# Attention and mixture of experts in one kernel: weights times values for two key tiles at a time, one mask product per unit

**Profiler page.** One profiled execution on the slowest core, in us unless ns is written; L12 is line 12 of the kernel. 1 busy time (PEld: TensorE's weight loads), 2 busy tenths in 40 slices (PEclk: granted clock), 3 DMA queues, 4 the chain that ended last, 5 costly groups with the idle time before them and its releaser, 6 DMA issues. The chain is left out here.

```text
span 1923.8 us, 37208 instructions
## 1 busy us (share of the span) xinstructions
PE 1785.2 (93%) x13046; PEld 1323.7 (69%) x13046; DVE 1274.3 (66%) x2528; ACT 1107.8 (58%) x2114; POOL 1171.9 (61%) x1435
## 2 busy tenths in 40 slices
PE   2689989999899989998989999999999998999998
PEld 2345555555555555554467888888888888888887
DVE  6788887888878888777446554455454454566566
ACT  5246656666566656664655666666666676333332
POOL 3455547666566775763546777677777786444443
PEclk9699999999999999999889999999999999999999
DMA  1433444444345444444646666666666664555553
GB/s 55 154 115 113 129 135 133 151 157 152 114 141 167 151 133 146 149 132 154 221 164 195 193 212 209 202 201 216 209 196 206 224 219 154 163 147 151 149 155 96
DMA packets 232323, 310.89 MB, mean 162 GB/s; under 512 B 18987, under 2 KB 197301, under 8 KB 225973
## 3 DMA queue, kind: packets, MB, share of 16 engines
q1 hardware_dynamic: 219892, 275.49, 45.2%
q0 software_dynamic: 12288, 33.57, 5.6%
HBM read 210.12 MB, written 98.86 MB: 161 GB/s over the span
## 5 line engine op out<-in xcount | busy, mean ns | idle before, releaser
L650 ACT ACTIVATE pT<-st_ps 128x512 f32<-128x512 f32 x682 | 371.6, 560 | 295.5 <-PE st_ps L1268 249.9
L928 DVE TENSOR_REDUCE mx<-s_ps 128x1 f32<-128x512 f32 (+3 forms) x704 | 430.4, 636 | 119.0 <-PE s_ps L1242 113.5
L1979 PE MATMUL gu<-xc,w_up_h 128*128 128x512 f32 (+1 forms) x1120 | 336.0, 383 | 2.0 <-POOL w_up_l L1646 1.0
L1240 PE MATMUL s_ps<-k_aug,q_aug 97*128 97x512 bf16 (+3 forms) x1024 | 285.2, 312 | 40.5 <-DVE mx L928 30.5
L1839 DVE TENSOR_TENSOR hf<-sil,gu 128x512 f32<-128x512 f32 (+1 forms) x220 | 143.7, 653 | 265.6 <-ACT sil L1744 265.3
L1266 PE MATMUL st_ps<-q_aug,k_aug 99*128 99x512 bf16 (+1 forms) x992 | 269.1, 304 | 14.0 <-ACT pT L650 14.0
L1842 DVE TENSOR_TENSOR hid_l<-hf,hid_h 128x512 fp32r<-128x512 f32 (+1 forms) x220 | 168.7, 767 | 147.6 <-ACT hid_h L1746 147.6
L1746 ACT ACTIVATE hid_h<-hf 128x512 fp32r<-128x512 f32 (+1 forms) x220 | 133.1, 605 | 181.1 <-DVE hf L1839 181.1
L1979 PEld LDWEIGHTS gu<-xc,w_up_h 128*128 128x128 f32 x1120 | 203.6, 188 | 46.3 <-issue 6.2
L1744 ACT ACTIVATE sil<-gu 128x512 f32<-128x512 f32 (+1 forms) x220 | 123.9, 563 | 187.4 <-PE gu L1979 187.3
L1240 PEld LDWEIGHTS s_ps<-k_aug,q_aug 97*128 97x128 bf16 x1024 | 100.8, 99 | 182.3 <-DVE mx L928 111.2
(11 more groups left out here) (260 smaller groups left out, 4068.5 us busy)
## 6 DMA issues: line engine op xcount, KB each, us to landing
early_raw<-in_L_ffn_w_dram SPq DMA_DIRECT2D x60, 512.0 KB, 6.5
w_raw<-in_L_ffn_w_dram SPq DMA_DIRECT2D x57, 512.0 KB, 5.7
part_scr<-parts SPq DMA_DIRECT2D x64, 384.0 KB, 5.3
q_aug<-part_scr SPq DMA_DIRECT2D x192, 128.0 KB
k_aug<-part_scr SPq DMA_DIRECT2D x192, 128.0 KB
early_raw<-expert_rows SPq DMA_DIRECT2D x34, 512.0 KB, 3.9
expert_results<-yo SPq DMA_DIRECT2D x32, 512.0 KB, 3.3
x_sb<-in_L_attn_x_dram SPq DMA_DIRECT2D x16, 512.0 KB, 4.4
```

The source lines that it names most:

```text
L650: fn(pT[:, j % 2, h:h + heads, 0:w], unit_view(column_bank(b, u), heads, w), ACT.Exp).then_inc(exp_done, 1)
L928: vec.tensor_reduce(mx[:, q, h:h + heads], unit_view(s_ps[(NU * b + u) % 3], heads, keys), AX_X, ALU.max).then_inc(s_max, 2)
L1240: mm(v[:, n], q_aug[par][0:ROWS_S, h0 + n, P * q:P * (q + 1)], k_aug[par][0:ROWS_S, h0 + n, 0:keys], start=True, stop=False)
L1979: last = mm(gu[m % 2][:, a, 0:width(n)], w_up[wpar][x][:, a, c, P * m:P * (m + 1)], xc[par][:, y, c, 0:width(n)], start=k == 0, stop=k == ...
```

**Starting point.**

- median of 3 runs (lowest to highest): 1925.93 us (1922.34 to 1926.35)
- profiled execution, its span: 1925.5 us, 1923.8 us
- mean granted TensorE clock: 0.978
- busy share of the span: TensorE, VectorE, ScalarE, GpSimd: 93%, 66%, 58%, 61%
- busy us from 300 to 700 us (attention): TensorE, VectorE, ScalarE: 378.3, 325.2, 260.1
- weights times values (L1279), instructions and busy us, whole span: 2048, 192.3
- mask products of row scores (L1242): 1024, 203.5
- mask products of column scores (L1268): 992, 194.1

**Computes.**

```python
# x: (16, 512, 256); 16 heads of 16 columns; xn = layernorm(x)
Q, K, V = relu(xn @ Wq + bq), relu(xn @ Wk + bk), relu(xn @ Wv + bv)      # split into heads
scores = einsum('bqhd,bkhd->bhqk', Qh, Kh) / sqrt(dh)
scores = where(key_mask == 0, NEG, scores); scores = where(tril == 0, NEG, scores)
attn = softmax(scores, axis=-1) * query_mask
out = einsum('bhqk,bkhd->bqhd', attn, Vh).reshape(B, T, U) + xn
attention = gamma * (out - mean) / sqrt(var + EPS) + beta
# router: top 2 of 8 experts and one shared expert, 256 -> 512 -> 256, silu(x w1) * (x w3) w2
result = x + attention + moe(xn) + shared(xn)
```

**Modification.**

`weigh` is called for two key tiles at a time, two steps after the last unit of the second. The exponentials have one buffer per key tile of their own size. The values of a head take 17 columns (16 and a column of ones) instead of 32; the product still reads 32 columns, so its last 15 are those of the following heads. In the scores the mask product comes first, once for all heads of a unit, with the mask broadcast, and the heads' products are added to it.

```diff
-        v_aug = [sb(f"v_aug{i}", [P, NT, H, 32]) for i in range(2)]
+        v_rows = [sb(f"v_aug{i}", [P, NT * H * (D + 1) + 32 - D - 1]) for i in range(2)]
+        v_aug = [v[:, 0:NT * H * (D + 1)].rearrange("p (t h e) -> p t h e", t=NT, h=H) for v in v_rows]
...
-        pT = sb("pT", [P, 2, GH, S])
+        pT = [sb(f"pT{j}", [P, GH, S - P * j]) for j in range(NT)]
...
-        NPV = GROUPS * NT
+        PAIRS = NT // 2
+        NPV = GROUPS * PAIRS
...
                 if u == first_unit[g, j]:
-                    await_(act, pv_done, NPV * b + NT * g + j - 1)
-                fn(pT[:, j % 2, h:h + heads, 0:w], unit_view(column_bank(b, u), heads, w), ACT.Exp).then_inc(exp_done, 1)
+                    await_(act, pv_done, NPV * b + PAIRS * (g - 1) + j // 2 + 1)
+                fn(pT[j][:, h:h + heads], unit_view(column_bank(b, u), heads, w), ACT.Exp).then_inc(exp_done, 1)
...
# row_scores; column_scores has the same with cmask[:, 1:2] and v[:, :, 0:P]
                 v = unit_view(s_ps[(NU * b + u) % 3], heads, keys)
+                mm(v[:, :, keys - P:keys], identb[:], cmask[:, 0:1].to_broadcast([P, heads, P]), start=True, stop=False,
+                   skip_group_check=True)
                 for n in range(heads):
-                    mm(v[:, n], q_aug[par][0:ROWS_S, h0 + n, P * q:P * (q + 1)], k_aug[par][0:ROWS_S, h0 + n, 0:keys],
-                       start=True, stop=False)
-                    last = mm(v[:, n, keys - P:keys], identb[:], cmask[:, 0], start=False, stop=True)
+                    last = mm(v[:, n], q_aug[par][0:ROWS_S, h0 + n, P * q:P * (q + 1)],
+                              k_aug[par][0:ROWS_S, h0 + n, 0:keys], start=False, stop=n == heads - 1,
+                              skip_group_check=True)
                 last.then_inc(s_scored, 1)
...
-            def weigh(b, par, g, j):
-
-                if (g, j) == (0, 0):
+            def weigh(b, par, g, pair):
+
+                if (g, pair) == (0, 0):
                     await_(pe, vaug_done, b + 1)
-                await_(pe, exp_done, NU * b + last_unit[g, j] + 1)
-                if j == 0:
+                await_(pe, exp_done, NU * b + last_unit[g, 2 * pair + 1] + 1)
+                if pair == 0:
                     await_(pe, ot_copied, GROUPS * b + g)
-                for n in range(GH):
-                    last = mm(oT[32 * n:32 * (n + 1), P * j:S], v_aug[par][:, j, GH * g + n],
-                              pT[:, j % 2, n, 0:S - P * j], start=j == 0, stop=j == NT - 1,
-                              tile_position=(0, 32 * n), skip_group_check=True)
+                for j in (2 * pair, 2 * pair + 1):
+                    for n in range(GH):
+                        at = (D + 1) * (H * j + GH * g + n)
+                        last = mm(oT[32 * n:32 * (n + 1), P * j:S], v_rows[par][:, at:at + 32], pT[j][:, n],
+                                  start=j == 0, stop=j == NT - 1, tile_position=(0, 32 * n), skip_group_check=True)
                 last.then_inc(pv_done, 1)
...
-                    if tail and s < 2:
-                        weigh(i - 1, 1 - par, GROUPS - 1, NT - 2 + s)
+                    if tail and s == 1:
+                        weigh(i - 1, 1 - par, GROUPS - 1, PAIRS - 1)
...
-                            for j in range(NT):
-
-                                if last_unit[g, j] + 2 == s:
-                                    weigh(i, par, g, j)
+                            for pair in range(PAIRS):
+
+                                if last_unit[g, 2 * pair + 1] + 2 == s:
+                                    weigh(i, par, g, pair)
```

More of the change, by code:

```diff
@@ L167, in attention_phase @@
         negT = sb("negT", [2 * HH, 2, S], BF16)
-        pT = sb("pT", [P, 2, GH, S])
+        pT = [sb(f"pT{j}", [P, GH, S - P * j]) for j in range(NT)]
         oTs = sb("oTs", [P, 2, S])
         rsum = sb("rsum", [P, NT, GH])
-        brow, browp, rw_sb = oTs[0:1, 0], oTs[0:1, 1], pT[0:E, 0, 0, 0:C]
+        brow, browp, rw_sb = oTs[0:1, 0], oTs[0:1, 1], pT[0][0:E, 0, 0:C]
         y = sb("y", [P, NT, C])
@@ L648, in exps @@
                 if u == first_unit[g, j]:
-                    await_(act, pv_done, NPV * b + NT * g + j - 1)
-                fn(pT[:, j % 2, h:h + heads, 0:w], unit_view(column_bank(b, u), heads, w), ACT.Exp).then_inc(exp_done, 1)
+                    await_(act, pv_done, NPV * b + PAIRS * (g - 1) + j // 2 + 1)
+                fn(pT[j][:, h:h + heads], unit_view(column_bank(b, u), heads, w), ACT.Exp).then_inc(exp_done, 1)
             def copy_out(b, g):
-                await_(act, pv_done, NPV * b + NT * (g + 1))
+                await_(act, pv_done, NPV * b + PAIRS * (g + 1))
                 await_(act, o_ps, GROUPS * b + g - 1)
@@ L746, in _ @@
             vec.memset(ones[:], 1.0).then_inc(ones_ready, 1)
-            vec.memset(v_aug[0][:, :, :, D + 1:32], 0.0)
-            vec.memset(v_aug[1][:, :, :, D + 1:32], 0.0)
+            vec.memset(v_rows[0][:, NT * H * (D + 1):], 0.0)
+            vec.memset(v_rows[1][:, NT * H * (D + 1):], 0.0)
             vec.memset(v_aug[0][:, :, :, D:D + 1], 1.0)
@@ L1263, in column_scores @@
                 v = unit_view(column_bank(b, u), heads, S - P * j)
+                mm(v[:, :, 0:P], identb[:], cmask[:, 1:2].to_broadcast([P, heads, P]), start=True, stop=False,
+                   skip_group_check=True)
                 for n in range(heads):
                     h = GH * g + h0 + n
-                    mm(v[:, n], k_aug[par][0:ROWS_ST, h, P * j:P * (j + 1)], q_aug[par][0:ROWS_ST, h, P * j:S],
-                       start=True, stop=False)
-                    last = mm(v[:, n, 0:P], identb[:], cmask[:, 1], start=False, stop=True)
+                    last = mm(v[:, n], k_aug[par][0:ROWS_ST, h, P * j:P * (j + 1)], q_aug[par][0:ROWS_ST, h, P * j:S],
+                              start=False, stop=n == heads - 1, skip_group_check=True)
                 last.then_inc(st_scored, 1)
-            def weigh(b, par, g, j):
-                if (g, j) == (0, 0):
+            def weigh(b, par, g, pair):
+                if (g, pair) == (0, 0):
                     await_(pe, vaug_done, b + 1)
-                await_(pe, exp_done, NU * b + last_unit[g, j] + 1)
-                if j == 0:
+                await_(pe, exp_done, NU * b + last_unit[g, 2 * pair + 1] + 1)
+                if pair == 0:
                     await_(pe, ot_copied, GROUPS * b + g)
-                for n in range(GH):
-                    last = mm(oT[32 * n:32 * (n + 1), P * j:S], v_aug[par][:, j, GH * g + n],
-                              pT[:, j % 2, n, 0:S - P * j], start=j == 0, stop=j == NT - 1,
-                              tile_position=(0, 32 * n), skip_group_check=True)
+                for j in (2 * pair, 2 * pair + 1):
[3 more added lines that the diff above has]
+                                  start=j == 0, stop=j == NT - 1, tile_position=(0, 32 * n), skip_group_check=True)
                 last.then_inc(pv_done, 1)
```

**Estimate beforehand.** TensorE was taken to bound most of the attention part. 28 us from fewer entries and 3 us from masks gave up to 31 us, of which 18 were to come through: 1908 us, range 1893 to 1923.

**Effect.** Change in run time: +0.15%.

The changed kernel takes 1928.03 us (median of 42 runs) against 1924.86 us for the kernel before (42 runs): ratio 1.0015, 95% interval 1.0008 to 1.0022. That is slower by about 3 us, or 0.15%: the interval leaves out 1, but in practice nothing came of the change. The prediction had 1908 us.

A forecast was written before the change was run, and what follows sets the result against it.

The forecast's parts named there:

- TensorE bounds most of it: Attention part, about the first half of the run: TensorE, busy 378 of 400 us, was taken to set most of the time.
- 60% of its saving: Of up to 31 us of TensorE time, VectorE and its stalls keep some 40%; 18 us come through.
- ScalarE loses its wait for a freed half of the exponentials, which mostly isn't on the path: ScalarE no longer waits for a freed half of the exponentials' buffer; mostly off the path, no gain in us given.
- The saving of a pair: Weights times values on TensorE: entries to the four-headed form fall from 16 to 8 a batch, 28 us at most.
- The masks: Mask products in the scores: 128 become 88 a batch, columns stay, only instruction overhead goes, 3 us in all.
- The way to the other side: Longer weighing pieces leave VectorE without banks 0.6 us more in 64 groups: 38 us less 31 saved, 1933 us; slower 0.07.

**Why the prediction was wrong.**

In one view, read from one iteration of each trace (us), outside the routing iterations, that is, those in which tokens are assigned to experts (every fourth). The first two columns count from the transposes of a batch's normalised rows on TensorE; a round goes from one batch's truncation of the layernorm quotient on VectorE to the next batch's:

| kernel | first projection starts | second projection read | round | ratio to before |
|---|---|---|---|---|
| before | 5.6 | 11.1 | 53.3 | 1 |
| masks alone | 5.6 | 11.1 | 53.1 | 0.998 |
| masks, buffers, 17 columns; all tiles alone | 5.6 | 10.4 | 52.2 | 0.992 |
| the same, tiles 2 and 3 together | 5.6 | 10.4 | 51.9 | 0.992 |
| the same, tiles 0 and 1 together | 6.45 | 11.3 | 53.9 | 1.004 |
| the change: both pairs together | 6.45 | 11.3 | 53.5 | 1.0015 |

**The main cause.** The change consists of a part that gains 0.8% and a part that takes it back. Separate buffers of exponentials (with the 17-column values) and the new masks, with every key tile weighed alone, bring 1924 us to 1909.6 us. Weighing tiles 0 and 1 together takes it back: 1933.9 us with that pair alone, 1928.0 us with both. It moves tile 0 of the first group of heads out of a place where TensorE waits anyhow (with the tile gone it stands idle there for 0.96 us) to right ahead of the first projection, which starts 0.86 us later. The traces show the same once more ahead of the fourth projection (idle 1.31 instead of 0.32 us), after which the round is 1.7 us late. That the pair of tiles 0 and 1 costs this is shown by runs; how it divides between the two places is read from the traces, and no run moved one of them alone. Weighing tiles 2 and 3 together is harmless: it gains nothing measurable by itself (1908.0 against 1909.6 us), and 0.2% beside the pair of tiles 0 and 1.

**"TensorE bounds most of it": the step that failed.** The prediction took TensorE's 378 busy us of 400 for the bound and let 60% of its saving through. Nothing came through: TensorE was busy 28 us less between 130 and 880 us, and the run was no shorter. The attention phase is a round of 53 us across all engines: the layernorm quotient truncated on VectorE, 13.3 us of GpSimd, the transposes at once, 40 us of projections and layernorm steps that hand over between TensorE, ScalarE, GpSimd and VectorE, and the next truncation. TensorE was busy 51.4 us of the 53.25 us of such a round before and 49.4 of 53.5 us after; what it saved became waiting inside the round. So it was nearly full, and yet it was the place of its work in the round that counted, not the amount. The Trainium skill, "Perfetto Trace Analysis", section "Identifying the Most-Contended Engine", advises to optimise first the engine with the highest occupancy, though it warns that for TensorE busy time is a poor measure of how near it is to its peak. By occupancy this case pointed to TensorE (95% from 130 to 880 us), and taking 28 us off it in this way earned nothing. What the profile before could have shown is the wait ahead of the transposes: short (0.3 us), but ended by the same GpSimd operation in nine of fourteen iterations.

**That a round bounds was tested, and also that it is more than GpSimd.** Two of GpSimd's wide operations (4.4 us a batch) left out of the kernel before gave 1900.7 us, 1.1% less, though GpSimd was busy only 61% of the run. Most of this came in the routing iterations and the rounds behind them (20 of the 25 us that the rounds lost in the traces); a round outside them fell by only 0.5 us, to 52.7, since TensorE then reached the transposes 4.0 us after its input was ready. The same cut in the changed kernel gave 1900.2 us: no better than without the change. So GpSimd's part hid half a microsecond a round and not the whole saving of nearly 2; the 40 us behind the transposes were just as long with less TensorE work in them.

**"ScalarE loses its wait for a freed half of the exponentials, which mostly isn't on the path": wrong.** It was 18.4 us of waits in 400 us, and one of them in each iteration lay ahead of ScalarE's reading of the second projection. With one buffer per key tile (and values of 17 columns, which no run separates from it) the second projection was read 0.7 us earlier and the round went from 53.1 to 52.2 us, from a ratio of 0.998 to 0.992. Part of the wait came back as a wait for scores (109 us in 400 with the new masks alone, 124 with the buffers too). Even so, a small wait on an engine busy 65% counted for more than all the time taken off TensorE.

**The saving of a pair: right in size, worth nothing.** The prediction had a fixed cost of 0.22 us each time TensorE enters and leaves the form in which four heads share the array, and counted 28 us in all. 1.97 us in two pieces against 1.74 us in one were measured, 0.23 us saved. The Trainium skill, "TensorEngine Tiling (Array Packing)", section "Key Properties", says that a change of the tiling mode drains TensorE; a fixed cost at each entry, saved once per pair, agrees with it.

**The masks: right in size.** 3 us were forecast from the instructions' overhead; the new masks alone measured a ratio of 0.9982 (0.9969 to 0.9995), about 3.5 us. The changed kernel with the old masks put back took 1933.8 us, 6 us more; its rounds add up to the same time, and the rest is not explained.

**The way to the other side: the right piece, the wrong reason.** The prediction's danger was that the 1.7 us piece starves VectorE in each of 64 groups. VectorE's wait for scores hardly grew (49.6 to 50.8 us in 400). What costs is where two of an iteration's long pieces stand: each delays what is behind it by 0.86 us, the 1.09 us of the tile that has moved there less the 0.23 us saved by joining it. In the place that it left nothing is gained for that, since what TensorE waited for there comes no earlier. The round is 1.6 us longer (51.9 to 53.5). The pair of the third group moved too and left no such wait.

**What to carry to other kernels.**

In a software pipeline that hands each batch through several engines, follow one batch's milestones from iteration to iteration before trusting a busy share: the sum of the parts of that round is the time as long as no engine fills it, and then less work beside it earns nothing. Shortening one part helps only down to the next bound (here 0.5 us of the 4.4 us cut from GpSimd, outside the routing iterations). Before merging two pieces of work, look at what stood at the place that the first of them leaves (here a wait that it filled) and at what starts right behind the place where both land. Test a change of several parts one part at a time: here one part gained 0.8% and another hid it.

**What the runs showed that was not expected.**

More idle TensorE is not free. With one GpSimd operation of 2.0 us done twice in the changed kernel, a batch took 3.6 us more (50 us over 14 batches): after an idle 3.00 us ahead of the transposes and the short stretches of work behind it, the granted clock was 0.51 for some 7 us, over the first projections, in most iterations. In the changed kernel the same places stayed at full clock in most iterations (idle 1.01 us ahead of the transposes), with half clock for about 24 us in all of the twelve iterations from the third on, against 14 us in the kernel before (one trace each).

The changed kernel's own spread goes with the clock too. Of its 44 profiled runs the 22 with a mean granted clock of 0.977 or more took 1925.4 us on average, the 12 with 0.974 or less 1931.2 us. Which is cause and which is effect no run here separates.
